# Shared expert weights loaded during the first attention and split during routing

**Trace summary.** How to read it: one execution, slowest core, us unless ns; L and a number is a source line. 1 busy time by engine, 2 the same in 40 slices (tenths; PEclk the granted TensorE clock), 3 DMA queues, 4 the chain that set the end, 5 groups by cost and what they waited for, 6 DMA issues and landing times. The chain is left out here.

```text
span 2114.2 us, 44734 instructions
## 1 busy us (share of the span) xinstructions
PE 1646.3 (78%) x15006; PEld 1329.7 (63%) x15006; DVE 1280.3 (61%) x3146; ACT 1021.4 (48%) x2430; POOL 896.0 (42%) x900
## 2 busy tenths in 40 slices
PE   1899996379957884059999999999999537889940
PEld 1777774367746774036776777767776437888840
DVE  3577776466645664555556555655555446888855
ACT  1677774232205553046655666556665305666620
POOL 1555552110005553454555444554443106666634
PEclk9999998589968998569999999999999658999975
DMA  2100000210005663300000000000000015555622
GB/s 63 32 26 26 25 18 2 60 45 1 0 20 174 185 179 95 122 21 9 9 9 10 15 9 9 8 9 16 9 2 2 1 34 200 189 191 197 206 88 69
DMA packets 72525, 125.81 MB, mean 60 GB/s; under 512 B 16894, under 2 KB 52458, under 8 KB 67242
## 3 DMA queue, kind: packets, MB, share of 16 engines
q1 hardware_dynamic: 54890, 63.07, 10.1%
q0 software_dynamic: 17472, 60.60, 8.9%
HBM read 108.95 MB, written 14.64 MB: 58 GB/s over the span
## 5 line engine op out<-in xcount | busy, mean ns | idle before, releaser
L1157 DVE CUSTOM_DVE_ANT_0 L_xattn_wq<-attn_psS,attn_off 100x361 f32<-100x361 f32 x256 | 135.6, 530 | 255.7 <-PE attn_psS L1018 255.7
L1104 ACT ACTIVATE L_xattn_wo<-L_xattn_wq,attn_least 100x361 f32<-100x361 f32 x256 | 153.0, 598 | 159.0 <-DVE attn_least L1157 158.3
L1283 POOL TENSOR_TENSOR attn_rms<-attn_rms,minus_half 128x16 f32<-128x16 f32 (+1 forms) x64 | 186.6, 2916 | 5.3
L692 ACT ACTIVATE attn_probs<-attn_masked,attn_least 100x361 f32<-100x361 f32 x256 | 151.5, 594 | 22.8 <-DVE attn_least L739 14.9
L739 DVE CUSTOM_DVE_ANT_0 attn_masked<-attn_psS,attn_off 100x361 f32<-100x361 f32 x256 | 120.9, 525 | 15.8 <-PE attn_psS L593 15.8
L745 DVE COPY attn_probsT<-attn_psT 128x300 f32<-128x300 f32 x224 | 96.2, 465 | 52.1 <-PE attn_psT L603 52.1
L448 PE MATMUL experts_ps<-experts_xsT_high,experts_w_high 128*128 128x256 f32 x320 | 99.5, 311 | 35.2 <-ACT experts_whole L1881 24.2
L1024 PEld LDWEIGHTS attn_psT<-identity,L_xattn_wo 100*128 100x128 f32 (+1 forms) x768 | 80.8, 151 | 67.7 <-issue 58.4
L1163 DVE COPY attn_probsT<-attn_psT 128x300 f32<-128x300 f32 x256 | 119.2, 466 | 1.4 <-PE attn_psT L1024 1.4
L1913 DVE TENSOR_TENSOR experts_hid_low<-experts_whole,experts_hid_high 128x256 fp32r<-128x256 f32 (+1 forms) x224 | 96.2, 429 | 38.9 <-ACT experts_hid_high L1877 33.5
L1900 DVE TENSOR_TENSOR experts_w_low<-experts_w_raw,experts_w_high 128x2048 fp32r<-128x2048 f32 x40 | 91.8, 2296 | 40.9 <-ACT experts_w_high L1864 40.8
(11 more groups left out here) (360 smaller groups left out, 5563.7 us busy)
## 6 DMA issues: line engine op xcount, KB each, us to landing
experts_ew_raw<-in_L_ffn_ew_dram SPq DMA_DIRECT2D x48, 512.0 KB, 5.0
attn_ctx_raw<-in_ctx_dram SPq DMA_DIRECT2D x32, 361.0 KB, 3.1
results_dram<-experts_ys SPq DMA_DIRECT2D x20, 256.0 KB
results_dram<-experts_ys SPq DMA_DIRECT2D x16, 250.0 KB
rows_dram<-x_normed SPq DMA_DIRECT2D x2, 1600.0 KB
shared_w<-in_L_ffn_sw_dram SPq DMA_DIRECT2D x6, 512.0 KB, 6.5
x_tokens<-in_x_dram SPq DMA_DIRECT2D x1, 1600.0 KB
out_dram<-x_tokens SPq DMA_DIRECT2D x4, 400.0 KB
```

What stands on the lines that cost most here:

```text
L692: nc.scalar.activation(probs[:, i % 8, :], masked[:, i % 4, :], ACT.Exp, bias=least[:, q, h:h + 1], scale=-1.0, accum_out=total[:, q, h:h ...
L1104: nc.scalar.activation(probs[:, i % 4, :], masked[:, i % 2, :], ACT.Exp, bias=least[:, h:h + 1], scale=-1.0, accum_out=total[:, h:h + 1]). ...
L1157: nc.vector.tensor_tensor_reduce(masked[:, i % 2, :], psS[i % 2][0:S, 0:KEYS], off[:, b % 2, :], 1.0, 3e38, ALU.add, ALU.min, least[:, h:h ...
L1283: pool.tensor_tensor(rms[0:rows, t, :], rms[0:rows, t, :], core.half[0:rows, 0:HEADS], ALU.pow).then_inc(rms_ready, 1)
```

**Starting point.**

| what | value |
|---|---|
| median of 3 runs | 2116.07 us (2114.86 to 2119.13) |
| profiled execution | 2116.0 us |
| its span in the profile | 2114.2 us |
| TensorE busy | 1646.3 us (78%) |
| VectorE busy | 1280.3 us (61%) |
| ScalarE busy | 1021.4 us (48%) |
| GpSimd busy | 896.0 us (42%) |
| routing of the first layer, first and last transfer issue by the timeline | 389.37 to 421.88 us |

**Task.**

```python
logits = flat @ gate_w                                 # 1600 tokens, 16 experts
scores = softmax(logits, -1) + gate_b
_, topi = top_k(scores, 2)
...                                                    # each expert takes its tokens by weight
shared = vmap(lambda w1, w3, w2: _swiglu(flat, w1, w3, w2))(sw1, sw3, sw2)   # 2 shared experts
out = out + shared.mean(0)
# _swiglu: silu(x @ w1) * (x @ w3) @ w2, with w1, w3: 256x512 and w2: 512x256
```

**Modification.** The shared weights' place in SBUF is allotted ahead of the first attention instead of ahead of routing. Their load is issued by SyncE early in the first attention, after the first mask. In routing ScalarE rounds them before it waits for its Exp, and GpSimd makes the low parts right after its `before` table. The shared phase has no split of weights left in ScalarE and VectorE; TensorE waits once for all low parts instead of in each turn of its loop.

```diff
 class SharedWeights:
+    def allot_parts(self, ctx):
+        self.parts = [[ctx.enter_context(self.core.nc.sbuf_tensor(f"shared_{n}_{part}", buf.shape, mybir.dt.float32r)) for part in ("high", "low")]
+                      for n, buf in (("w1", self.w1), ("w3", self.w3), ("w2", self.w2))]
+
+    def round(self, act):
+        act.wait_ge(self.loaded, 16 * 3 * SHARED)
+        for s in range(SHARED):
+            for buf, parts in zip((self.w1, self.w3, self.w2), self.parts):
+                self.core.nc.scalar.copy(parts[0][:, s], buf[:, s]).then_inc(self.high, 1)
+
+    def subtract(self, pool):
+        n = 0
+        for s in range(SHARED):
+            for buf, parts in zip((self.w1, self.w3, self.w2), self.parts):
+                n += 1
+                pool.wait_ge(self.high, n)
+                pool.tensor_tensor(parts[1][:, s], buf[:, s], parts[0][:, s].bitcast(F32), ALU.subtract).then_inc(self.low, 1)
...
@@ narrow_attention_phase, SyncE
                 load_mask(0)
+                following.load(sync)
                 for b in range(1, B):
                     load_ctx(b)
                     load_mask(b)
@@ route_phase, SyncE
-                        following.load(sync)
                         sync.wait_ge(back, 16 * 9)
@@ route_phase, GpSimd
                         pool.affine_select(out=before[:], in_=before[:], compare_op=ALU.is_ge, fill=-2e-38,
                                            base=-N, pattern=[[1, 2 * N]], channel_multiplier=-1).then_inc(before_ready, 1)
+                        following.subtract(pool)
@@ route_phase, ScalarE
+                    if layer == 0:
+                        following.round(act)
                     act.wait_ge(asked_exp, 1)
@@ shared_phase, TensorE
+                pe.wait_ge(given.low, 3 * SHARED)
                 with pe.Fori(0, B // Q // 2) as i:
...
-                            pe.wait_ge(w_low, CREDIT + 3 * s + 2)
...
-                        pe.wait_ge(w_low, CREDIT + 3 * SHARED)
@@ shared_phase, ScalarE
-                act.wait_ge(given.loaded, 16 * 3 * SHARED)
-                for s in range(SHARED):
-                    for buf, parts in zip(raw, w):
-                        nc.scalar.copy(parts[0][:, s], buf[:, s]).then_inc(w_high, 1)
@@ shared_phase, VectorE
-                n = 0
-                for s in range(SHARED):
-                    for buf, parts in zip(raw, w):
-                        n += 1
-                        dve.wait_ge(w_high, CREDIT + n)
-                        v.tensor_tensor(parts[1][:, s], buf[:, s], parts[0][:, s].bitcast(F32), ALU.subtract).then_inc(w_low, 1)
```

More of the change, by code:

```diff
@@ L163, in __init__ @@
             ("w1", [P, SHARED, KD, FF0]), ("w3", [P, SHARED, KD, FF0]), ("w2", [P, SHARED, FF0 // P, D])))
-        self.loaded = nc.alloc_semaphore("shared_loaded")
+        self.loaded, self.high, self.low = (nc.alloc_semaphore(f"shared_{n}") for n in ("loaded", "high", "low"))
+    def allot_parts(self, ctx):
[13 more added lines that the diff above has]
+                pool.tensor_tensor(parts[1][:, s], buf[:, s], parts[0][:, s].bitcast(F32), ALU.subtract).then_inc(self.low, 1)
     def load(self, sync):
@@ L456, in need, with narrow_attention_phase @@
         engine.wait_ge(sem, n)
-def narrow_attention_phase(core, given):
+def narrow_attention_phase(core, given, following):
     nc, ins = core.nc, core.ins
@@ L1578, in shared_phase @@
     with Phase(core, "shared") as ph:
-        raw = (given.w1, given.w3, given.w2)
-        w = [[ph.sb(f"w{n}_{part}", shape, R) for part in ("high", "low")] for n, shape in (
-            (1, [P, SHARED, KD, FF0]), (3, [P, SHARED, KD, FF0]), (2, [P, SHARED, FC, D]))]
+        w = given.parts
         x = [[ph.sb(f"x{q}_{part}", [P, KD, G], R) for part in ("high", "low")] for q in range(2)]
@@ L1586, in shared_phase @@
         ps1, ps3, psY = ([ph.ps(f"{n}{j}") for j in range(2)] for n in ("ps1", "ps3", "psY"))
-        w_high, w_low, x_split, both, silu, taken, hid_high, hidden, y_ready, y_taken = (ph.sem(n) for n in (
-            "w_high", "w_low", "x_split", "both", "silu", "taken", "hid_high", "hidden", "y_ready", "y_taken"))
+        x_split, both, silu, taken, hid_high, hidden, y_ready, y_taken = (ph.sem(n) for n in (
+            "x_split", "both", "silu", "taken", "hid_high", "hidden", "y_ready", "y_taken"))
         ranking.use(ph, weights)
@@ L2038, in program @@
         logits1 = ctx.enter_context(nc.sbuf_tensor("logits1", [S, B, E1], F32))
[L2039 to L2042, removed]
         with ExitStack() as layer0:
@@ L2047, in program @@
                 with ExitStack() as shared:
-                    given = SharedWeights(core, shared)
+                    together = SharedWeights(core, shared)
+                    with ExitStack() as first:
+                        given = AttentionWeights(core, first, 0)
+                        norm_phase(core, "norm_a0", following=given)
+                        narrow_attention_phase(core, given, together)
+                    together.allot_parts(shared)
                     with nc.sbuf_tensor("x_normed0", [S, B, D], F32) as core.xn:
                         norm_phase(core, "norm_f0", (ins["L0_ffn_gate_w"], None, logits0))
-                        route_phase(core, 0, logits0[:], weights, slots, place, ranking=ranking, following=given)
-                    shared_phase(core, acc, given, ranking, weights)
+                        route_phase(core, 0, logits0[:], weights, slots, place, ranking=ranking, following=together)
+                    shared_phase(core, acc, together, ranking, weights)
                 invert_phase(core, 0, place, tokens, slots, ranking)
```

**After the run.** New time over old: 1.0041, so close to no change.

The changed kernel took 2123.77 us (median of 5 runs, 2121.26 to 2126.46) where the kernel before took 2115.18 us beside it (2114.26 to 2119.13). The ratio is 1.0041, with a 95% interval from 1.0029 to 1.0053: slower by some 8.6 us, outside the range of the prediction. The profiled execution of the changed kernel took 2121.26 us, the fastest of its five, so its trace shows a smaller difference (5.3 us against the 2116.0 us of the profiled execution before) than the medians.

A forecast was written before the change was run, and what follows sets the result against it. It took VectorE's chain to set routing's end and TensorE's wait for weights to delay the shared experts: 12.2 - 7.2 - 0.7 = +4.3 us, less 1.3 us, about +3 us. Forecast 2119.0 us, range 2114.5 to 2122.5.

The forecast's parts named there:

- Routing ends 12.2 us later by exclusion: In routing, GpSimd's six subtractions alternate with VectorE's two-SBUF-operand instructions, 2.85 us a period, ending the chain about 12.2 us later.
- 7.2 us gained, since TensorE no longer waits for the weights: At the shared experts' start, the first product would wait only for the tokens' split: 426.64 instead of 433.88 us.
- 0.7 us gained, since SyncE no longer issues the loads at the end of routing: SyncE, spared 3.28 us of issuing loads from 418.60 us, reaches the waits ending the phase sooner, counted as 0.7 us.
- ScalarE's rounding is done ahead of its Exp: In routing, ScalarE's roundings of the shared weights are done before its Exp is asked for; no cost counted.
- A semaphore wait less in each of TensorE's 32 turns gives 1.3 us back: In TensorE's loop in the shared experts, 32 dropped waits at an estimated 0.04 us each give back 1.3 us.
- The loads during attention cost nothing: In the first attention, the weights' loads should cost nothing, coming well before the second context tile is split.
- Nothing else changes: Unspoken: the sum has no term beyond routing, the shared experts' start, TensorE's loop there and the loads during attention.
- The way to a clear loss that the prediction named: In routing, six subtractions hold VectorE for 14.3 us with only 7.2 us regained, ending at 2123.2 us; slower given 0.30.

The follow-up runs named there:

- the repeat: The changed kernel run and traced once more with no edit; 2124.41 us against 2117.18 us for the kernel before, ratio 1.0031.

**Why the prediction was wrong.**

The main cause of the measured loss was named rightly: in routing GpSimd's six subtractions of 128x1024 shut VectorE's chain out. The chain was 12.3 us longer in the trace; with the six subtractions moved behind the chain the kernel took 2114.33 us, with them made by VectorE 2111.07 us, against 2124.41 us for the changed kernel timed beside them; and six such subtractions alone, added to the kernel before, cost 18.1 us, 12.4 of them in routing. But the prediction put the sum at +3 us and a loss inside 0.2%, and the time of 2123.77 us lies outside its range of 2114.5 to 2122.5. What failed is the rest of the sum: a gain of 1.3 us that did not come, and everything outside routing and the start of the shared experts put at nothing, where the traces show 1.3 us at the combination, about 1 us in the attention and, in some executions, 2.4 to 4.9 us by TensorE's clock. Step by step:

- *Routing ends 12.2 us later by exclusion.* It was 12.3 us. The way there was different: the prediction let the two engines alternate, so that six instructions of VectorE would each wait for one of GpSimd. In the trace one instruction waited through the affine_select and five subtractions, and a second one through the rest of the sixth; the others took their usual 0.42 us. The sum is alike because what counts is how long GpSimd reads without a break, less what VectorE gets done meanwhile. The trace agrees with the Trainium skill ("SBUF — State Buffer", section "Who interferes with whom"), by which a VectorE instruction with two SBUF inputs contends with a GpSimd instruction that reads SBUF. That VectorE got in neither behind the affine_select nor behind any of the first four subtractions is shown by the 14.07 us alone.
- *7.2 us gained, since TensorE no longer waits for the weights.* The wait from GpSimd's first cast to the first product went from 10.05 to 2.94 us: 7.1 us.
- *0.7 us gained, since SyncE no longer issues the loads at the end of routing.* From the start of the chain's last instruction in routing to GpSimd's first cast of the shared experts it is 435.27 - 418.51 = 16.76 us against 423.83 - 406.31 = 17.52 us: 0.8 us.
- *ScalarE's rounding is done ahead of its Exp.* Right: with the subtractions moved behind the chain, and the rounding where the change puts it, VectorE's subtraction took 2.57 us and the Exp was not held; in the changed kernel the roundings end at 395.02 us.
- *A semaphore wait less in each of TensorE's 32 turns gives 1.3 us back.* This step failed. It was an estimate that no row carried. From the first product of the shared experts to GpSimd's first instruction behind them the changed kernel took 165.2 us against 165.6, and three variants with the same TensorE program and no delay in routing took 165.5 to 165.9 us: at most 0.4 us, and that is what the clock explains, which rose 3.8 us after the first product where it rose 4.6 us after it before.
- *The loads during attention cost nothing.* Off by about 1 us: they delay the attention's own small constants, whose wait grew from 1.62 to 2.71 us. Issuing the loads halfway through the attention took that away, but made GpSimd wait 8.7 us there for a context tile, which cost 1.6 us, and the time showed no gain (10.3 us over the kernel before, in place of 7 to 9). Whether the 1 us reaches the end can't be seen: routing began between 383.70 and 392.46 us in eight traces, and 5.7 us apart in two whose programs are alike up to there.
- *Nothing else changes.* This unspoken step failed most. GpSimd's first gather of the combination, which collects the experts' results, starts 1.3 us later in all five traces in which GpSimd has six instructions more in routing, and in none of the three others; a fetch of program code begins in that wait, which may be why. And in three of four traces with the longer routing TensorE's clock stayed low for longer or fell again in the shared experts, which took 2.4 to 4.9 us more. Whether the longer routing or chance brings this about is open.

Together: 12.3 - 7.1 - 0.8 = 4.4 us up to the first product (4.5 by the trace), plus 1 us in the attention, plus 1.3 us at the combination, make about 6.7 us; the interval of the ratio spans 6.1 to 11.2 us. The profiled execution, at +5.3 us, is one without the fall of the clock. The 2 us or so that are left agree in size with the falls seen in the other traces, but which part of the median they make was not shown.

The way to a clear loss that the prediction named, the subtractions holding VectorE for their whole 14.3 us with nothing regained but the 7.2 us, ended at 2123.2 us and so close to the measured time. In routing it was not what happened: the delay was 12.3 us. That its number lies close is chance: the time was reached by the smaller losses behind it.

**What to carry to other kernels.**

An idle GpSimd is not a free one: what counts is whether VectorE's chain at that moment has instructions with two SBUF operands, and work that reads SBUF in long consecutive instructions delays such a chain by nearly its whole length (here by 12.3 of 14.0 us). Look for a stretch in which VectorE itself waits: the same low parts, made by VectorE in 6.90 us during the trip through DRAM, turned a loss of about 7 us into a gain of 6. And a sum of a few microseconds needs room for what a shift sets off further on, in starts of other phases and in the clock.

**What the runs showed of the hardware that was not expected.**

- VectorE's waiting instruction did not get its turn behind each instruction of GpSimd: it waited 14.07 us through the affine_select and five subtractions and got in ahead of the sixth, 14.08 us in the repeat and 14.08 us with the six subtractions added alone.
- GpSimd's first gather of a phase 400 us later started after 16.5 to 16.7 us of idle time in all five traces with six more GpSimd instructions, and after 15.3 us in the three without. A fetch of 8 KB of program begins 2.02 to 2.13 us before it in the five, and 0.77 to 1.05 us behind it in the three. That the gather waits for the fetch was not tested.
- TensorE's granted clock rose from 0.50 to 1.00 (1.2 to 2.4 GHz) 3.4 to 8.9 us after the first product of the shared experts, and fell again some 27 to 29 us after it in three of eight executions of nearly the same TensorE program (0.79 to 0.83 on the mean of 8 us, against 1.00), all three with the longer routing ahead, and in two of them once more some 150 us after it. Each fall came 0.5 to 1 us behind a wait of 1.07 us of TensorE, in a phase in which it is busy for 160.7 of 165 us; the same wait stands 32 times in the eight traces, with five falls.
